# Four row groups of an adjacency matrix loaded twice, their fourths requested by GpSimd in eight shares; piece requests moved ahead of a group's last steps

**Profiler page.** The page is one execution under the profiler, slowest core; times in us unless marked ns, Lnnn a source line. Parts: engine busy times, 40 slices in busy tenths (PEclk is TensorE's granted clock), DMA queues, the critical chain, the costliest instruction groups (busy, mean ns, idle before and its releaser), DMA issues.

```text
span 942.7 us, 16686 instructions
## 1 busy us (share of the span) xinstructions
PE 819.6 (87%) x6662; PEld 572.8 (61%) x6662; DVE 404.9 (43%) x437; ACT 214.1 (23%) x398; POOL 191.7 (20%) x326
## 2 busy tenths in 40 slices
PE   5889999999999999999999999978675856585665
PEld 4666777767767777777777667855443534353443
DVE  1223231323232222323122375167776777586763
ACT  1342332332333223223223245201000100000000
POOL 3120000000000000000000065026345543644342
PEclk9999999999999999999999999679788988888887
DMA  8999989999999899998989131386898889889970
GB/s 250 261 277 266 270 268 267 265 266 295 251 270 263 265 261 271 270 271 261 274 263 253 41 128 57 117 275 233 327 391 315 312 318 393 309 294 341 386 280 6
DMA packets 171766, 244.61 MB, mean 259 GB/s; under 512 B 38508, under 2 KB 100052, under 8 KB 171732
## 3 DMA queue, kind: packets, MB, share of 16 engines
q1 hardware_dynamic: 98480, 128.65, 47.7%
q0 software_dynamic: 39168, 94.45, 27.3%
q10 hardware_dynamic: 34084, 21.03, 8.8%
HBM read 242.72 MB, written 1.31 MB: 259 GB/s over the span
## 4 chain that ended last, share of the span: by engine, by line
PE 66%; DMA 18%; POOL 7%; SPq 3%; DVE 3%; ACT 1%; issue 1%; ACTq 1%; POOLq 0%; DVEq 0%
PE ps L828 19%; PE ps L799 18%; DMA raw<-in_adj_dram 17%; PE ps L784 14%; PE ps L960 8%; POOL raw L248 4%; PE ps L810 2%; DVE tt L741 2%; DMA rawq<-in_adj_dram 1%; PE ps L892 1%; SPq L330 1%; PE ps L897 1%; PE ps L905 1%; PE ps L874 1%; PE ps L938 1%
## 5 line engine op out<-in xcount | busy, mean ns | idle before, releaser
L960 PE MATMUL ps<-tt,Zm 128*64 128x256 f32 x1600 | 213.0, 427 | 92.2 <-DVE tt L741 91.2
L741 DVE STREAM_TRANSPOSE tt<-raw 128x1280 f32<-128x1280 f32 x160 | 226.1, 1477 | 102.1 <-DMA raw<-in_adj_dram 99.5
L960 PEld LDWEIGHTS ps<-tt,Zm 128*64 128x64 f32 x1600 | 131.4, 155 | 166.2 <-issue 111.6
L616 DVE TENSOR_TENSOR hT<-hT,ps 128x512 f32<-128x512 f32 x100 | 68.7, 687 | 338.9 <-PE ps L828 338.9
L402 ACT COPY AT<-ps 128x1024 f32<-128x1024 f32 x140 | 134.8, 1015 | 286.7 <-PE ps L828 286.3
L799 PE MATMUL ps<-raw,E 128*64 128x256 f32 x1600 | 190.4, 382 | 0.0
L799 PEld LDWEIGHTS ps<-raw,E 128*64 128x64 f32 x1600 | 114.0, 138 | 58.1 <-issue 2.7
L784 PE MATMUL ps<-ident,raw 128*128 128x128 f32 x1120 | 139.0, 278 | 0.0
L784 PEld LDWEIGHTS ps<-ident,raw 128*128 128x128 f32 x1120 | 122.2, 142 | 24.7 <-issue 24.2
L828 PE MATMUL ps<-AT,y 128*64 128x256 f32 x1120 | 136.3, 385 | 0.0
L828 PEld LDWEIGHTS ps<-AT,y 128*64 128x64 f32 x1120 | 74.3, 136 | 41.6 <-issue 10.5
(11 more groups left out here) (83 smaller groups left out, 374.5 us busy)
## 6 DMA issues: line engine op xcount, KB each, us to landing
raw<-in_adj_dram SPq DMA_DIRECT2D x100, 1024.0 KB, 7.0
raw<-in_adj_dram POOLq DMA_DIRECT2D x144, 640.0 KB, 11.0
rawq<-in_adj_dram ACTq DMA_DIRECT2D x120, 128.0 KB, 4.0
rawq<-in_adj_dram SPq DMA_DIRECT2D x120, 128.0 KB, 6.9
raw<-in_adj_dram SPq DMA_DIRECT2D x8, 640.0 KB
raw<-in_adj_dram ACTq DMA_DIRECT2D x8, 640.0 KB
out_dram<-X SPq DMA_DIRECT2D x20, 64.0 KB, 2.3
X<-in_x_dram SPq DMA_DIRECT2D x1, 512.0 KB, 9.7
```

Source lines behind the costliest of these rows:

```text
L616: dve.tensor_tensor(cols, cols, ps[:, BANK_P2 + g % 2, :], ALU.add).then_inc(h_added, 1)
L741: dve.transpose(tt[:, v % TBUF, :, rows].rearrange("p j (b r) -> p j b r", r=BLK), blocks).then_inc(tt_made, 1)
L960: ins = pe.matmul(acc(m)[half:half + D, :], Zm[:, k, :], tt[:, v % TBUF, i, :], start=(k < 2), stop=(k >= SETS - 2))
```

**Starting point.**

| What | Value |
|---|---|
| Time, median of three | 945.86 us |
| The profiled execution: its own time; span | 944.5 us; 942.7 us |
| TensorE, VectorE, GpSimd busy | 87%, 43%, 20% |
| Mean DMA rate over the span | 259 GB/s |
| First pass, 162 to 214 us: TensorE busy, DMA share, rate | 52.00 of 52 us, 0.99, 272 GB/s |
| Second pass, 700 to 800 us: TensorE, VectorE busy, DMA share, rate | 70.62, 71.85 of 100 us, 0.92, 337 GB/s |
| VectorE's transpose in the second pass | 160 of 1477 ns, 102.1 us idle before them, 99.5 us of it for DMA |
| GpSimd's request of a fourth of a piece | 144 of 651 ns |

**Reference program.**

```python
e = concat([pu * (diag_u * x[:2048] @ W_u) + x[:2048],
            pi * (diag_i * x[2048:] @ W_i) + x[2048:]])
h = adj @ (adj.T @ e)                                    # first pass over adj
x = layernorm(x + layernorm(h) * gamma + beta + x)
XB = x @ B.T
u = tanh(concat([x, t]) @ W1 + b1) @ W2 + b2
u = u + adj @ XB - sum(adj, axis=1) * XB                 # second pass over adj
x = layernorm(x + u)
```

**Change tried.** Four groups (0, 3, 6, 9) instead of three are loaded twice, so TensorE turns six. GpSimd requests all fourths, from either queue before; each fourth is asked for with its rows dealt into eight shares, and the sum into `hT` undoes that order for these groups, in two additions. Four half-group slots serve instead of six. In the second pass GpSimd asks for piece 4, and then, for each group m, for pieces 5+2m and 6+2m before it finishes group m. VectorE turns three tiles of a group's first piece, then three of its second, and then the last of either.

```diff
-TURN_AT = {0: 2, 5: 7, 9: 9}
+TURN_AT = {0: 1, 3: 4, 6: 7, 9: 9}
-RQ = HALVES * NV
+RQ = 4
+LOAD_AT = {2: (4, 5), 5: (6, 7)}
+TURNS = [(h, 0) for h in range(TBUF)] + [(h, 1) for h in range(TBUF)] + [(h, c) for h in range(TBUF, TPG) for c in range(PIECES)]
...
-        def load_vgroup(eng, J, first_col, v, quarters, landed):
-            for h in range(HALVES):
...
-                    src = adj_v[:, VGROUPS[v] * HALVES + h, :, bass.ds(first_col + q * QC, QC)]
+        def load_unit(eng, J, first_col, u):
+            g, h = VGROUPS[u // HALVES], u % HALVES
+            slot = u % RQ
+            if not (isinstance(J, int) and HALVES * NV * J + u < RQ):
+                eng.wait_ge(vt_made, HALVES * NV * J + u - RQ + 1)
+            rows = slice((g * HALVES + h) * HROWS, (g * HALVES + h + 1) * HROWS)
+            for q in (0, 2, 1, 3):
+                src = adj[rows, bass.ds(first_col + q * QC, QC)].rearrange("(x e) c -> e x c", e=SHARES)
+                eng.dma_start(rawq[q * BLK:(q + 1) * BLK, slot, :, :], src).then_inc(rawq_in[slot], 16)
...
-                eng.wait_ge(p2_done, 2 * (NG * (NB - 1) + (0, 4, 7, 10)[n]))
+                eng.wait_ge(p2_done, 2 * (NG * (NB - 1) + (2, 5, 9, 9)[n]))
...
+            with pool.Fori(1, NB) as J:
+                first_col = pool.snap(J * W)
+                for u in range(HALVES * NV):
+                    load_unit(pool, J, first_col, u)
...
-            for m in range(2, NG2):
-                for c in range(PIECES):
-                    n = m * PIECES + c
-                    wait_slot(pool, n)
-                    for q in (0, 2, 1, 3):
-                        load_quarter(pool, n, q, raw2_pool[slot_of(n)])
-                finish(m - 2)
-            finish(NG2 - 2)
-            finish(NG2 - 1)
+            load_piece(FIRST)
+            for m in range(NG2):
+                for n in range(FIRST + 1 + PIECES * m, min(FIRST + 1 + PIECES * (m + 1), PIECES * NG2)):
+                    load_piece(n)
+                finish(m)
...
+                    for h in range(HALVES):
+                        cols = hT[:, g * G * P + h * HROWS:g * G * P + (h + 1) * HROWS].rearrange("p (i b e) -> p i b e", i=RI1, b=RB1)
+                        sums_h = ps[:, BANK_P2 + g % 2, h * HROWS:(h + 1) * HROWS].rearrange("p (b e i) -> p i b e", b=RB1, i=RI1)
+                        ins = dve.tensor_tensor(cols, cols, sums_h, ALU.add)
```

More of the change, by code:

```diff
@@ L55 @@
 HALVES = 2
-RQ = HALVES * NV
+RQ = 4
+LOAD_AT = {2: (4, 5), 5: (6, 7)}
 QC = W // 4
-LOAD_AFTER = (5, 7, 9)
-RB1 = G * P // HALVES // 32
+HROWS = G * P // HALVES
+RB1 = HROWS // 32
+SHARES = 8
+RI1 = 32 // SHARES
 H_FREE = 2
@@ L82 @@
 TBUF = 3
-SHARES = 8
+TURNS = [(h, 0) for h in range(TBUF)] + [(h, 1) for h in range(TBUF)] + [(h, c) for h in range(TBUF, TPG) for c in range(PIECES)]
 FIRST = 4
@@ L205, in build @@
         t_done, at_ready = sem("t_done"), sem("at_ready")
-        rawq_sp = [sem(f"rawq_sp{c}") for c in range(RQ)]
-        rawq_act = [sem(f"rawq_act{c}") for c in range(RQ)]
+        rawq_in = [sem(f"rawq_in{c}") for c in range(RQ)]
         vt_made = sem("vt_made")
@@ L235, in build @@
         out_v = out.rearrange("(t p) d -> p t d", p=P)
-        adj_v = adj.rearrange("(m b r) c -> r m b c", b=RB1, r=BLK)
         x_v = x.rearrange("(t p) d -> p t d", p=P)
@@ L248, in load_quarter, with unit_in @@
             eng.dma_start(raw2[q * BLK:(q + 1) * BLK, slot_of(n), :, :], src).then_inc(landed, 16)
-        def load_vgroup(eng, J, first_col, v, quarters, landed):
-            for h in range(HALVES):
[L254 to L258, removed]
-                    src = adj_v[:, VGROUPS[v] * HALVES + h, :, bass.ds(first_col + q * QC, QC)]
-                    eng.dma_start(rawq[q * BLK:(q + 1) * BLK, slot, :, :], src).then_inc(landed[slot], 16)
-        def vgroup_in(eng, J, u, landed):
-            eng.wait_ge(landed[u % RQ], 32 * (HALVES * NV // RQ * J + u // RQ + 1))
+        def load_unit(eng, J, first_col, u):
[7 more added lines that the diff above has]
+                eng.dma_start(rawq[q * BLK:(q + 1) * BLK, slot, :, :], src).then_inc(rawq_in[slot], 16)
+        def unit_in(eng, J, u):
+            eng.wait_ge(rawq_in[u % RQ], 16 * Q * (HALVES * NV // RQ * J + u // RQ + 1))
         def wait_slot(eng, n):
@@ L270, in wait_slot @@
                 m, c = divmod(n - SLOTS, PIECES)
-                eng.wait_ge(tt_made, PIECES * TPG * m + PIECES * (TPG - 1) + c + 1)
+                eng.wait_ge(tt_made, PIECES * TPG * m + TURNS.index((TPG - 1, c)) + 1)
             elif n == SLOTS - 1:
@@ L330, in load_block @@
                     sp.dma_start(raw[:, s, :, :], adj_cols[:, g, :, bass.ds(first_col, W)]).then_inc(raw_in[s], 16)
-                    if g in LOAD_AFTER:
-                        load_vgroup(sp, J, first_col, LOAD_AFTER.index(g), (0, 1), rawq_sp)
             load_x(0)
@@ L386, in keep_tiles @@
             def keep_tiles(J, peeled):
-                first_col = J * W if peeled else act.snap(J * W)
                 if not peeled:
-                    load_vgroup(act, J, first_col, 0, (2, 3), rawq_act)
                     copy_yT(J)
@@ L403, in keep_tiles @@
                                      ps[:, b0:b0 + 2, :]).then_inc(at_ready, 1)
[L404 to L409, removed]
             copy_xsT(0)
@@ L499, in _ @@
             pool.memset(minus_half[:, :], -0.5).then_inc(half_made, 1)
+            for u in range(min(RQ, HALVES * NV)):
+                load_unit(pool, 0, 0, u)
             pool.memset(hT[:, SCRATCH:N], 0.0).then_inc(hT_zeroed, 1)
@@ L507, in _ @@
                 pool.tensor_tensor(xg, xg, bet[:, :].unsqueeze(1).to_broadcast([P, G, D]), ALU.add).then_inc(base_made, 1)
+                for u in LOAD_AT.get(g, ()):
+                    load_unit(pool, 0, 0, u)
+            with pool.Fori(1, NB) as J:
+                first_col = pool.snap(J * W)
+                for u in range(HALVES * NV):
+                    load_unit(pool, J, first_col, u)
             pool.wait_ge(p1_done, 2 * NB * NG)
@@ L559, in finish, with load_piece @@
                 pool.tensor_tensor(R[:, tiles, :], o[:, :, :], ovar[:, 2, :].unsqueeze(2).to_broadcast(wide), ALU.mult).then_inc(out_made, 1)
-            for m in range(2, NG2):
-                for c in range(PIECES):
-                    n = m * PIECES + c
-                    wait_slot(pool, n)
-                    for q in (0, 2, 1, 3):
-                        load_quarter(pool, n, q, raw2_pool[slot_of(n)])
-                finish(m - 2)
-            finish(NG2 - 2)
-            finish(NG2 - 1)
+            def load_piece(n):
+                wait_slot(pool, n)
+                for q in (0, 2, 1, 3):
+                    load_quarter(pool, n, q, raw2_pool[slot_of(n)])
+            load_piece(FIRST)
[3 more added lines that the diff above has]
+                finish(m)
         @block.vector
@@ L605, in turn_vgroup @@
                     u = HALVES * v + h
-                    vgroup_in(dve, J, u, rawq_sp)
-                    vgroup_in(dve, J, u, rawq_act)
+                    unit_in(dve, J, u)
                     blocks = rawq[:, u % RQ, :, :].rearrange("p b (j c) -> p j b c", c=BLK)
@@ L614, in add_h @@
                 dve.wait_ge(p2_done, 2 * (NG * (J - 1) + g + 1))
-                cols = hT[:, g * G * P:(g + 1) * G * P]
-                dve.tensor_tensor(cols, cols, ps[:, BANK_P2 + g % 2, :], ALU.add).then_inc(h_added, 1)
+                if g in PGROUPS:
+                    cols = hT[:, g * G * P:(g + 1) * G * P]
+                    dve.tensor_tensor(cols, cols, ps[:, BANK_P2 + g % 2, :], ALU.add).then_inc(h_added, 1)
+                else:
+                    for h in range(HALVES):
+                        cols = hT[:, g * G * P + h * HROWS:g * G * P + (h + 1) * HROWS].rearrange("p (i b e) -> p i b e", i=RI1, b=RB1)
+                        sums_h = ps[:, BANK_P2 + g % 2, h * HROWS:(h + 1) * HROWS].rearrange("p (b e i) -> p i b e", b=RB1, i=RI1)
+                        ins = dve.tensor_tensor(cols, cols, sums_h, ALU.add)
+                    ins.then_inc(h_added, 1)
             def make_consts():
@@ L730, in _ @@
             for m in range(NG2):
-                for h in range(TPG):
-                    v = m * TPG + h
-                    if v >= TBUF:
+                for h, c in TURNS:
+                    v, n = m * TPG + h, m * PIECES + c
+                    if c == 0 and v >= TBUF:
                         dve.wait_ge(tt_read, 2 * (v - TBUF + 1))
[L735 to L741, removed]
+                    if h == 0:
+                        piece_in(n)
+                    blocks = raw2[:, slot_of(n), :, h * TJ * BLK:(h + 1) * TJ * BLK].rearrange("p b (j c) -> p j b c", c=BLK)
+                    rows = slice(c * PROWS, (c + 1) * PROWS)
+                    dve.transpose(tt[:, v % TBUF, :, rows].rearrange("p j (b r) -> p j b r", r=BLK), blocks).then_inc(tt_made, 1)
         @block.tensor
@@ L955, in _ @@
                     v = m * TPG + t
```

(2 more changed lines are left out.)

**Estimate beforehand.** The prediction took TensorE, with DMA close behind, to bound the first pass and late requests the second. About nothing from the first and 40 us less from the second gave 906 us, range 882 to 930 us.

**After the run.** Change in run time: -3.3%.

The changed kernel took 913.12 us (911.51 to 916.65, four runs) against 944.78 us for the kernel before on the same chip: a ratio of 0.967, with a 95% interval of 0.961 to 0.972. The profiled execution spans 911.2 us instead of 942.7.

What follows compares the result with a forecast made beforehand.

Steps and rivals of the forecast that it cites:

- TensorE's part of the first pass: First pass: without one group's 16 transposes, TensorE alone goes from 50.94 to about 49.0 us a block, 19 us less.
- DMA would take this gain away: First pass: DMA, 95% busy, needs 49.8 to 53.2 us a block; about nothing gained, 15 us less to 20 more.
- busy time per MB: First pass, DMA: long rows 3.35 us per MB; fourths 4.3 on ScalarE's queue, estimated 3.5 on GpSimd's.
- late requests held the second pass: Second pass: requests one piece ahead keep the queue filled; a group falls from about 16 to 13.5-14 us, 40 us less.

**Why the time was foretold rightly, and two of its terms were not.**

The change took 31.7 us off, 913.1 against 944.8 us, inside the range around the forecast 906. **The main cause is the second pass's requests, moved ahead of a group's last steps.** With the changed first pass, and VectorE turning tile by tile as before the change, early requests took 886.5 us and late ones 931.6: 45 us. The first pass gave 14 us (931.6 against 945.5 with the second pass as before; the interval allows 4 to 17), and the new order of turning gave 26.6 us back (913.1 against 886.5).

*TensorE's part of the first pass was right.* The forecast took 16 transposes, 1.90 us, out of a block of 50.94 us. Eight blocks went to 48.89. Of the 18.4 us that nine such blocks would make, 13.2 are left in the trace: the first block ends 3.6 us later than before (76.94 against 73.38 us), and the next one took 50.53 us. In the first block the second part of `x` is used at 20.6 us instead of 11.3, VectorE standing 12.2 us idle for it, while GpSimd's first 16 requests and SyncE's rows are in flight. That this early traffic delays it is read from the traces alone; no run moved it.

*That DMA would take this gain away was wrong, and this term was mis-sized: nothing forecast (between 15 us less and 20 more), 14 us less measured.* The forecast took busy time per MB from the share of the DMA engines (95% before), and from it made 49.8 to 53.2 us a block for the long rows and the fourths (the 128 KB loads of the groups that are loaded twice). On the old queues that count came near: four groups with the fourths asked for by SyncE and ScalarE took 951.7 us and 54.8 us a block, SyncE's requests following each other without a pause. But the limit was no price of the fourths. With the fourths on GpSimd's queue their price per MB was the same 4.2 us, where the forecast had estimated 3.5; that of the long rows fell from 3.35 to 3.0. The share was 1.00 to 1.02, and still some 300 GB/s arrived with SyncE waiting 335 of 390 us for TensorE. The rows' form did not do it: with the fourths asked for in the plain order of rows, GpSimd's queue gave the same 913.4 us. With all fourths on ScalarE's queue the rows landed in 7.7 us, instead of 16.5 with half of the fourths on SyncE's queue, and two blocks ran at 49.2 and 48.9 us. That run was no faster for it, 930 to 949 us: in its one trace, at 948.8 us, TensorE waited 17 us for copies of ScalarE that stood behind ScalarE's requests. So the rows came in time once no fourths stood on SyncE's queue, which brings them, and the gain was kept only with GpSimd asking. Why SyncE's requests back up once it has four groups' fourths, and not with three, stays open: it asks for only 0.5 MB more per block there.

The Trainium skill, "DMA: Bandwidth & Descriptors", section "Issuing engines are not separate DMA queues", says that asking from several engines only saves the time of asking, which it calls usually small beside the transfer. Here it is not small: the time differs by 38 us with who asks for the same fourths in the same order of rows (951.7 against 913.4), and SyncE's requests of rows had a median of 2.04 us, against 0.37 in the changed kernel.

*That late requests held the second pass was right.* VectorE's idle time for DMA in this pass went from 99.5 us to 2.2 between 620 and 905 us. The forecast of 13.5 to 14 us a group, and 40 us less, is near what the requests are worth with VectorE turning tile by tile as before: 13.5 us a group, 45 us less.

*The forecast passed over the third part of the change, the order of turning, and put it at nothing; it cost 26.6 us.* The new order fills all three tile buffers with halves of a first piece. The third must wait until TensorE has read the last tile of the group before, so no whole tile can be ready when TensorE comes to the new group. TensorE idled 3.1 us at each group, and the first half of a group's products then took 6.1 to 7.5 us, the second 4.5; in one group the granted clock was 0.50 of 2.4 GHz, the lower level, right after the idle time, and 1.00 in the second half. After the first two groups a group took 14.3 to 15.7 us. With the old order TensorE still idled some 2 to 3 us at most groups, there for rows to arrive at 398 GB/s, and a group took 13.5 us on average. The granted clock was 0.85 between 640 and 880 us, against 0.91 between 640 and 860 with the old order. The text of the change showed the wait: three buffers, three turns before the first second half, and a wait on a tile's reading.

The first pass gave 14 us more than forecast, and the second 18.4 us in the traces (45 less 26.6 in the runs) instead of 40, 22 less. That these two errors nearly cancelled is luck: the forecast of 906 us came within some 7 us from a sum with two wrong terms.

**What to carry to other kernels.**

A DMA busy share near 1.0 does not say that DMA is full. Look at who waits: if the queue that asks stands waiting for its consumer and loads land at once, there is room; if its requests follow each other without a pause and landings lengthen, there is none. The rate does not tell the two apart either: the first pass moved 268 GB/s before the change, with SyncE waiting for TensorE 291 of 390 us, and 268 GB/s with four groups' fourths on SyncE's and ScalarE's queues, with SyncE waiting 28 us. Keep small fourths off the queue that brings the rows the pace hangs on, and off an engine whose copies others wait for. And when a producer fills a ring of buffers, count which buffer the first *usable* item needs: finishing one whole item before starting the next asks for a buffer that is free earlier, and took 26.6 us off here.

**What the runs showed of the hardware.**

One core drew 391 GB/s on average over 240 us, 92.35 of the 93.92 MB on GpSimd's queue, and 392 to 405 in the slices after the first four, with early requests and the old order of turning. The Trainium skill, "DMA: Bandwidth & Descriptors", section "Bandwidth", gives about 358 GB/s as each core's share when both cores of an HBM domain stream, and 425 GB/s for a 16 MB transfer of a single core with the other idle. The program here runs on one core, and its 391 GB/s lie between the two.

The mean busy share of the DMA engines read 1.00 to 1.02 at 296 to 304 GB/s (blocks of the changed kernel), 0.99 at 365 and 1.04 at 398 GB/s (second pass). Rows of 512 bytes appear as packets between 512 bytes and 2 KB on SyncE's and ScalarE's queues, some 55,000 between 60 and 520 us before the change; with the same rows asked for by GpSimd no packet of that size appears.
